# A pre-norm attention and FP4 feed-forward block on one core: the second feed-forward tile of each step moved by one slot

**Profiler page.** The page is one execution under the profiler, slowest core; times in us unless marked ns, Lnnn a source line. Parts: engine busy times, 40 slices in busy tenths (PEclk is TensorE's granted clock), DMA queues, the critical chain, the costliest instruction groups (busy, mean ns, idle before and its releaser), DMA issues.

```text
span 3436.0 us, 75890 instructions
## 1 busy us (share of the span) xinstructions
PE 3048.5 (89%) x21871; PEld 2501.4 (73%) x21871; DVE 2533.7 (74%) x5144; ACT 1936.0 (56%) x4756; POOL 1748.9 (51%) x1951
## 2 busy tenths in 40 slices
PE   4999799998999999998999989999899989999855
PEld 3777577877777777777777777777777767777744
DVE  4666667787777867777777876778677786777766
ACT  2666565655665555565566556656556656555511
POOL 4555454564555555455455545555545554554521
PEclk7999899999999999999999999999999999999977
DMA  7333343433333343333443334333433334333310
GB/s 254 101 104 108 104 108 93 104 92 106 105 94 87 103 112 97 94 95 100 114 105 87 97 97 112 90 92 105 112 98 94 93 97 119 97 83 100 100 52 19
DMA packets 226648, 345.69 MB, mean 101 GB/s; under 512 B 56720, under 2 KB 101776, under 8 KB 226320
## 3 DMA queue, kind: packets, MB, share of 16 engines
q1 hardware_dynamic: 226320, 342.07, 36.8%
HBM read 112.21 MB, written 25.17 MB: 40 GB/s over the span
## 4 chain that ended last, share of the span: by engine, by line
PE 39%; DVE 28%; SPq 14%; issue 10%; DMA 5%; ACT 2%; DVEq 1%; POOL 1%; ACTq 0%; POOLq 0%
PE ps L659 7%; PE ps L784 6%; PE ps L767 6%; PE ps L661 6%; PE ps L660 6%; DVE rot L1063 5%; DVE nmax L1097 5%; SPq L519 4%; SPq L518 4%; SPq L517 4%; PE ps L751 3%; PE ps L752 3%; DVE qtmp L1022 2%; DVE h L1026 2%; DMA mid<-resid 1%
## 5 line engine op out<-in xcount | busy, mean ns | idle before, releaser
L1281 POOL TENSOR_SCALAR arena<-arena,rinv 128x128 f32<-128x128 f32 (+7 forms) x1029 | 800.3, 778 | 1483.3 <-DVE rinv L1105 1482.6
L915 ACT ACTIVATE arena<-ps,nmax 128x128 f32<-128x128 f32 (+7 forms) x1029 | 769.9, 748 | 707.1 <-DVE nmax L1097 676.3
L1097 DVE TENSOR_REDUCE nmax<-ps 128x1 f32<-128x128 f32 (+7 forms) x1029 | 765.7, 745 | 407.0 <-PE ps L754 387.9
L938 ACT COPY arena<-ps 128x512 f32<-128x512 f32 (+3 forms) x1538 | 695.4, 485 | 449.7 <-PE ps L767 310.2
L767 PE MATMUL ps<-identf,arena 128*128 128x128 f32 x4610 | 687.2, 276 | 5.0 <-ACT arena L938 3.6
L751 PE MATMUL ps<-kh,qs 128*128 128x384 f32 (+5 forms) x1541 | 565.5, 368 | 107.1 <-ACT arena L915 66.5
L784 PE MATMUL ps<-arena,v 128*64 128x256 f32 (+1 forms) x5120 | 555.2, 363 | 12.3 <-ACT arena L938 12.3
L752 PE MATMUL ps<-kl,qs 128*128 128x384 f32 (+5 forms) x1541 | 533.1, 347 | 0.0
L767 PEld LDWEIGHTS ps<-identf,arena 128*128 128x128 f32 x4610 | 500.8, 143 | 7.1 <-ACT arena L938 4.4
L784 PEld LDWEIGHTS ps<-arena,v 128*64 128x64 f32 x5120 | 345.6, 137 | 199.8 <-issue 31.9
L751 PEld LDWEIGHTS ps<-kh,qs 128*128 128x128 f32 x1541 | 299.7, 194 | 156.7 <-issue 116.3
(11 more groups left out here) (222 smaller groups left out, 5951.6 us busy)
## 6 DMA issues: line engine op xcount, KB each, us to landing
qs<-rot SPq DMA_DIRECT2D x1040, 64.0 KB, 2.0
kh<-rot SPq DMA_DIRECT2D x1040, 64.0 KB, 2.0
kl<-rot SPq DMA_DIRECT2D x1040, 64.0 KB, 2.0
w_in<-win_split SPq DMA_DIRECT2D x65, 512.0 KB, 3.8
w_v<-wv_split SPq DMA_DIRECT2D x33, 512.0 KB, 3.4
w_out<-wout_split SPq DMA_DIRECT2D x33, 512.0 KB, 4.0
resid<-in_x SPq DMA_DIRECT2D x9, 1024.0 KB, 5.9
mid<-resid SPq DMA_DIRECT2D x32, 256.0 KB, 3.4
```

What stands on the lines that cost most here:

```text
L915: act.activation(prob(u, 0, w).rearrange("p (c k) -> p c k", k=chunk), src, ACT.Exp, bias=nmax[:, u % STATS:u % STATS + 1], scale=1.0, acc ...
L938: act.copy(pt_dst(u, j0, nj), ps[:, 4 + tg % 2, 0:nj * P].rearrange("p (j q) -> p j q", q=P)).then_inc(pt_ok, 1)
L1097: dve.tensor_reduce(nmax[:, u % STATS:u % STATS + 1], ps[:, b0:b0 + w // chunk, 0:chunk], axis=AX.XY, op=ALU.max, negate=True).then_inc(ma ...
L1281: pool.tensor_scalar(pr, pr, rinv[:, u % STATS:u % STATS + 1], 1.0, ALU.mult, ALU.mult).then_inc(prob_ok, 1)
```

**Starting point.**

| quantity | before |
|---|---|
| median time of three runs | 3442.53 us |
| profiled execution, its own time | 3437.81 us |
| span of the profile | 3436.0 us |
| mean granted TensorE clock | 0.963 |
| PE busy | 3048.5 us, 89% |
| DVE busy | 2533.7 us, 74% |
| ACT busy | 1936.0 us, 56% |
| POOL busy | 1748.9 us, 51% |
| units of scores run (L1281) | 1029 |
| chain that ended last | PE 39%, DVE 28%, SPq 14%, issue 10%, DMA 5%, ACT 2% |

**Task.**

```python
def _L0_attn_ref(x, W_in, b_in, W_out, b_out):
    proj = x @ W_in.T + b_in
    ...
    q = _rope(q, sin, cos)
    k = _rope(k, sin, cos)
    att = jnp.einsum('bhqd,bhkd->bhqk', q, k) * jnp.asarray(scale, x.dtype)
    att = jnp.where(mask[None, None], att, jnp.asarray(-jnp.inf, x.dtype))
    att = jax.nn.softmax(att, axis=-1)
    y = jnp.einsum('bhqk,bhkd->bhqd', att, v)
    return y @ W_out.T + b_out

def _L0_ffn_ref(x, w_gate, w_up, w_down):
    gate = fp4_linear(x, w_gate)       # fp4_linear quantises x and w along the last dim
    y = fp4_linear(x, w_up)
    h = jax.nn.silu(gate) * y
    return fp4_linear(h, w_down)

x = x + _L0_attn_ref(_layernorm(x, axis=-1), ...)
x = x + _L0_ffn_ref(_layernorm(x, axis=-1), ...)
```

**Change tried.** The second feed-forward tile starts at slot 20 instead of 19 of its step, so each of its pieces runs one slot later, and its last piece falls in slot 37. A step is lengthened by that slot, and its slots 32 to 37 instead of 32 to 36 coincide with the first slots of the next. `HEAD`, computed from `SLOTS`, goes from 5 to 6. The last output projection stays in slot 36. The number of new slots per step stays 32; the whole program has one slot more, at its end, which works on a step that nothing uses.

```diff
 UNITS = 2 * 4 * 2 * 2
-SLOTS = UNITS + 4
+SLOTS = UNITS + 5
 HEAD = SLOTS + 1 - UNITS
...
 XT_SLOT, GU_SLOT, HT_SLOT, DN_SLOT = 4, (5, 7, 8, 10), (15, 16), 17
-FFN0 = (3, 19)
+FFN0 = (3, 20)
...
-PROJ_SLOT = (25, 29, 33, SLOTS)
+PROJ_SLOT = (25, 29, 33, SLOTS - 1)
```

**Estimate beforehand.** TensorE was taken to set the pace. About 0.8 us less per step, times 28, is 22 us, less some 3 us for the extra slot: about 19 us faster, 3424 us, between 3390 and 3454 us.

**Effect.** Run time went up by 3.8%.

The changed kernel takes 3569.78 us (median of four runs, 3566.11 to 3576.99) against 3442.8 us before: 127 us slower, a ratio of 1.0375 with a 95% interval of 1.0356 to 1.0395. The profiled span grew from 3436.0 to 3568.4 us, and the mean granted TensorE clock fell from 0.963 to 0.939.

A forecast was written before the change was run, and what follows sets the result against it.

The forecast's parts named there:

- the two waits of slot 24: TensorE's waits of 1.05 and 0.64 us in slot 24, expected to shrink by about 1 us together.
- the new wait: Between the two transposes of h: about 0.6 us, taking the place of a similar wait before the down product.
- smaller waits at the first tile's pieces: Step border: down product leaves slot 36, where DVE idled 2.07 us; first tile's next quantisation lags less; no separate gain given.
- The feared case: Longer DVE queue in slot 33 delays maxima and transposes' links, 1 us more per step: 3474 us; slower had chance 0.23.
- The extra slot: One more slot at the program's end, expected to cost some 3 us (98 us over 32 slots).

**Why the prediction was wrong.**

The forecast was 3424 us, about 19 us faster; the change made the kernel 127 us slower (3569.78 against 3442.8 us). The main cause is the second tile's quantisation of x, nine DVE operations and their layer norm: one slot later, they end directly ahead of the maximum and the rotary work that the next scores wait for, TensorE idles, and its granted clock falls to half as well. With these operations alone back in their old slots, and all else of the change kept, the kernel took 3486.87 us, 83 us less.

- **The step that failed: the two waits of slot 24 would shrink by 1 us a step.** They were 1.05 and 0.64 us in a step read before, and the forecast argued that the quantisation would share fewer slots with rotary work; it put the quantisation in slots 23 and 24, where it stood in slots 19 to 21. In the eighteenth step (step 17 from 0) TensorE's waits in slots 23 to 25 went from 0.41, 1.05 and 0.64 us to 1.49, 0.45 and 1.54 us (the 1.49 us are the first two in one, as the tile's transpose no longer stands between them; the other two came in), and in slots 23 to 31 of the 28 steps with tiles its idle time rose from 76.5 to 120.7 us, 1.6 us a step. The list of slots was read instead of DVE's queue. The first group of the quantisation now stands behind the first tile's addition, where DVE waits 0.81 us for the down product; the last group now stands in slot 22, ahead of the maximum and the rotary work of slot 23, which used to follow a slot without quantisation. In that step the maximum started 4.9 us into slot 23 instead of 2.8, and the rotary work ended 6.9 us in instead of 5.1. TensorE's slots 21 and 22 last 0.56 and 2.24 us there, so little work of its own hides this.
- **A dependence was left out.** The scores of slot 25 write a PSUM bank that the rotary work of slot 23 must have read. Before the change that had about 2 us to spare (rotary work ended at 1816.5, the scores began at 1818.5 us); after, it is a wait that ends 39.3 us of idle time in 33 places. With the quantisation put back it was 2.9 us in 5 places.
- **The clock was taken as fixed.** In slots 23 to 31 of the 28 steps TensorE lost 44 us to idleness, and 52 us more since the same matmuls ran slower: 201.4 us at half clock (1.2 of 2.4 GHz) against 71.7. With 24 transposes that nobody uses put into those waits, the half-clock time there fell to 34.1 us and the kernel took 3539.51 us, 30 us less, with more work. The Trainium skill, "TensorE: Matmul & The Clock Gate", section "What's actually happening", says that the gate is set "based on how busy the PE has been recently"; the two traces and that run agree.
- **One operation was lengthened by its new neighbour.** The quantisation's last multiplication took 1.36 us on average after, 0.42 before, and 0.42 again with the quantisation put back. In the eighteenth step it runs from 1875.02 to 1876.40 us, while POOL's subtraction runs from 1874.68 to 1876.12 us. The Trainium skill, "SBUF — State Buffer", section "Who interferes with whom", says that a DVE instruction with two inputs in SBUF contends with a GpSimd instruction that reads SBUF, and that the order of issue decides who is blocked; these times agree. Over the whole quantisation this cost 0.4 us a step (its nine operations took 4.43 us before and 4.83 after), as two others got shorter (1.20 to 0.91 and 0.91 to 0.40 us); the rest of the delay is one of order.
- **At the border of the steps the new wait was foreseen, but the gain came from the clock.** The forecast had smaller waits at the first tile's pieces against a new wait of 0.6 us between the two transposes of h. The new wait is 0.87 us in 27 places (23.4 us), and a second, of the output projection for DVE, rose by 21 us, against 26 us less time in slots 7 to 9. Slots 0 to 9 took 6 us less in all, but TensorE's idle time in them grew from 68.0 to 76.8 us; its busy time fell by 15 us, with 10.2 us at half clock against 34.1. The feared case, a DVE queue in slot 33 that costs 1 us a step, did not come. The extra slot, put at 3 us, shows as 2.1 us behind the last step (174.6 to 176.7 us).
- **The transfer queue was left out.** The second tile's store waits for the later down product, and in six of the seven first steps of a sequence the stores and the 24 placement transfers behind it start about 2.7 us later, past the time at which slot 16 needs them. Slots 15 to 17 of those steps lost 28 us, half of it idle time and half slower matmuls (37.5 us at half clock against none). With the store moved behind the last stores and loads of its step in the queue these slots lost nothing (74.9 against 79.2 us before) and the kernel took 3547.08 us, 16 to 23 us less. With the back half of the tile (quantisation of h, its transposes, the down product) moved alone the kernel took 3468.16 us, 29 us more than before, and showed 22 us of loss there.
- **What the rest cost.** With the transpose of x and the gate and up products one slot late besides that back half, the kernel took 3486.87 us, 19 us more; the scores' wait for the exponential then rose from 54.4 to 100.9 us. By the ratios to the kernel before (1.0087, 1.0141 and 1.0375), the back half cost 0.87%, these products and the transpose 0.54% and the quantisation 2.34%, each on top of the last; the quantisation moved alone cost 53 us (3491.73 us), so its price depends on what moves with it. Slots 10 to 14 of the last steps lost 14 us, 12 of them slower matmuls (23.9 us at half clock against none); what sets that off stays open.

**What to carry to other kernels.**

In a schedule by slots, follow each moved operation through its engine's queue: what it now stands behind, what now stands behind it, and when TensorE next needs that. Where TensorE has little work of its own, a microsecond of vector work ahead of a maximum becomes idle time, and a cluster of short idle times can cost more through the clock: here the matmuls took 52 us longer beside 44 us of idle time, and filling the waits gave 30 us of the time back. A store that is issued in order with loads is part of the schedule as well: one slot on its producer moves every transfer behind it.

**What the runs showed of the hardware that was not expected.**

In 21 of the 28 steps with tiles no single idle time in slots 23 to 25 was above 1.75 us, and the clock still fell: two to four of them (1.49, 0.45 and 1.54 us in one step) between short pieces of work were followed by half clock within slots 23 to 31 in every step, where it had been 14 of the 28 before. In the other seven, the last steps of the sequences, one wait of 5.2 to 5.6 us stands there (3.9 to 4.6 before). With the quantisation moved alone TensorE was idle as long in these slots (124 us against 121), mostly in one wait a step (about 3.1 us in those 21), and was at half clock for 153.6 us instead of 201.4.

Work without a use, 3.0 us of it per step (1.53 and 1.47 us), made the kernel 30 us faster. The mean granted clock of the whole run went from 0.939 to 0.963 with it, the value of the kernel before.
